# Softmax sums of a fused attention and FFN kernel: reciprocals by VectorE on 128x8 instead of by ScalarE through Ln and Exp

### Which function is being tuned?

```python
xn = layernorm(x)                                   # no gain
# attention: 16 heads of 64, one shared K and V head, causal over 4096 tokens
y = layernorm(xn) * ln_g + ln_b
q, (k, v) = y @ w_q.T, split(y @ w_kv.T)
attn = softmax(causal(q @ k.T * scale))             # row sums divide here
s = layernorm((attn @ v) @ w_out.T) * lno_g + lno_b
# FFN with block-16 FP4 quantised activations and weights (1024 -> 2816 -> 1024)
h = silu(fp4(xn) @ fp4(w_gate).T) * (fp4(xn) @ fp4(w_up).T)
g = silu(fp4(h) @ fp4(w_down).T)
out = x + s * g
```

### Which lines change?

At a pair's end VectorE now copies both banks of ps_o into a buffer U in SBUF (`pv_copy`, two buffers), and the next pair's PV waits for this copy alone. The row of sums of each head is spread by a small transfer over the 128 partitions (`spread_sums`: 512 values to 128x4 for each head), VectorE takes the reciprocal of 128x8 (`recip`), a second transfer stores it in device memory (`store_recip`), a third loads it, repeated over 64 partitions for each head, into rb (`load_recip`), and `norm` multiplies U by rb. ScalarE's `sums` is gone. All these transfers are issued by SyncE, in the plan's order. The plan reckons 7 us from the start of the copy to the spread sums and 9 us from the reciprocal to rb. It also takes transposes of quantised weights ahead of the other background jobs, issues the loads of the gate and up weights behind everything else, and lets ScalarE compute two layernorm factors ahead of one small bias load near the start. A quantisation buffer shrinks to make room for U.

```diff
@@ -24,6 +24,7 @@
 SIXTH_UP = float(np.nextafter(np.float32(1.0 / 6.0), np.float32(1.0)))
 N_CORES = 8
 NB = 6
+NU = 2
 NQOPS = 10
@@ -103,7 +104,7 @@
                 sp.append(("w", j[1] + 4))
             if j[1] == 0:
                 ve.append(("bkv",))
-                ac += [("kvb",), ("A", 2), ("A", 3)]
+                ac += [("A", 2), ("A", 3), ("kvb",)]
         if j == ("WQ", 1):
             ve += [("st", 2), ("st", 3)]
         ve.append(("ev", n))
...
@@ -188,7 +189,7 @@
     def begin(job):
         nonlocal cur
         if not cur:
-            for lst in (urgent, ops, wo, qts):
+            for lst in (qts, urgent, ops, wo):
                 if lst and lst[0] == job:
                     lst.pop(0)
                     break
@@ -216,14 +217,14 @@
         can_qk = qk < NE and steps[qk][0] <= swept and (qk < 2 or at("E", qk - 2) <= t)
         n = 0 if pv == NE else steps[pv][0] * 8 + steps[pv][1]
         can_pv = pv < qk and at("E", pv) <= t and (
-            steps[pv][2] > 0 or n == 0 or at("norm", n - 1) <= t)
+            steps[pv][2] > 0 or n == 0 or at("cp", n - 1) <= t)
         job = None
         m = cur[0] if cur else len(jobs)
         if at("ev", m - 2) <= t - .1:
             if cur:
                 job = jobs[cur[0]]
             else:
-                for lst in (urgent, ops, wo, qts):
+                for lst in (qts, urgent, ops, wo):
                     if lst and ready(lst[0], t):
                         job = lst[0]
                         break
@@ -257,17 +258,12 @@
         return None
     def ac_next(t):
-        nonlocal nGD, nfin, nA, nO, nR, nwo, ex
+        nonlocal nGD, nA, nO, nR, nwo, ex
         if nGD < NS and job_at("ev", "G3", nGD) <= t:
             ac.append(("GD", nGD))
             done[("GD", nGD)] = t + .75
             nGD += 1
             return .6
-        if nfin < 8 * NS and at("PV", pair_last(nfin)) <= t:
-            ac.append(("fin", nfin))
-            done[("fin", nfin)] = t + 1.9
-            nfin += 1
-            return 1.75
         if nA < NT and at("st", nA) <= t:
             ac.append(("A", nA))
             done[("A", nA)] = t + .75
@@ -304,7 +300,21 @@
         return None
     def ve_next(t):
-        nonlocal nnorm, nev, nnb, nst, nap, nob, no1, no2, qc, qi
+        nonlocal ncp, nrc, nnorm, nev, nnb, nst, nap, nob, no1, no2, qc, qi
+        if ncp < 8 * NS and ncp < nnorm + NU and at("PV", pair_last(ncp)) <= t:
+            ve.append(("cp", ncp))
+            done[("cp", ncp)] = t + 1.4
+            done[("d1", ncp)] = t + 7.
+            spev.append((t + 1.3, ("r1", ncp)))
+            ncp += 1
+            return 1.3
+        if at("d1", nrc) <= t:
+            ve.append(("rc", nrc))
+            done[("fin", nrc)] = t + 9.
+            spev.append((t + .2, ("r2", nrc)))
+            spev.append((t + 4., ("r3", nrc)))
+            nrc += 1
+            return .2
         if at("fin", nnorm) <= t:
             s, w = nnorm // 8, nnorm % 8
             if s < 2 or job_at("pe", "OP", 4 * (s - 2) + 3, 1) <= t:
@@ -322,12 +332,6 @@
                 if j[0] == "QT":
                     spev.append((t + d, ("qs", nev)))
                     done[("sto", qjobs[nev])] = t + d + 4.
-
-                    m = qjobs[nev]
-                    if m == n_gu - 1 or m == n_q - 1:
-                        for i in range(6):
-                            spev.append((max(t, at("ev", job_of[("G3", NS - 1)])) + d + 4. + 12. * i,
-                                         ("wg" if m == n_gu - 1 else "wu", i)))
                 nev += 1
                 return d
         if at("GD", nnb) <= t:
@@ -405,6 +409,11 @@
         if pv == NE and no2 == NT and qc == len(calls) and nev == len(jobs) and not qts \
                 and not ops and not cur:
             break
+
+    t_gu = max(at("sto", n_gu - 1), at("ev", job_of[("G3", NS - 1)]))
+    for i in range(6):
+        spev.append((t_gu + 12. * i, ("wg", i)))
+        spev.append((at("sto", n_q - 1) + 12. * i, ("wu", i)))
     sp += [it[1] for it in sorted(spev, key=lambda q: q[0])]
     return dict(steps=steps, NE=NE, calls=calls, pe=pe, ve=ve, ac=ac, sp=sp, jobs=jobs,
                 job_of=job_of, qjobs=qjobs)
...
@@ -532,6 +542,9 @@
             VhX = sba("VhX", [128, NT, 192], BF16)
             QT = sba("QT", [128, 2, 8, 512], BF16)
             expb = sba("expb", [128, NB, 2, 512], BF16)
+            U = sba("U", [128, NU, 2, 512])
+            rs = sba("rs", [128, NU, 8])
+            rr = sba("rr", [128, NU, 8])
         lnrep = AOn[:].rearrange("p a b c -> p (a b c)").bitcast(F32)
         lng = lnrep[:, 0:1024]
...
@@ -752,6 +768,35 @@
                 sp.dma_start(out=dst[:, j0:j0 + nj, :, :],
                              in_=src[:, j0:j0 + nj, :, :]).then_inc(d_wgu[i], 16)
+            def spread_sums(n):
+
+                sp.wait_ge(cp_ve, n + 1)
+                if n >= NU:
+                    sp.wait_ge(rc_ve, n - NU + 1)
+                for h in range(2):
+                    row = 64 * (1 - h)
+                    sp.dma_start(out=rs[:, n % NU, 4 * h:4 * h + 4],
+                                 in_=U[row:row + 1, n % NU, h, :]).then_inc(d_rs[n % NU], 16)
+
+            def store_recip(n):
+                sp.wait_ge(rc_ve, n + 1)
+                if n >= 2:
+
+                    sp.wait_ge(d_rb, 32 * (n - 1))
+                sp.dma_start(out=rr_s[n % 2].rearrange("a (p c) -> p a c", c=4),
+                             in_=rr[:, n % NU, :].rearrange("p (a c) -> p a c", c=4)
+                             ).then_inc(o_rr[n % 2], 16)
+
+            def load_recip(n):
+
+                sp.wait_ge(o_rr[n % 2], 16 * (n // 2 + 1))
+                if n > 0:
+                    sp.wait_ge(aon_ve, n)
+                for h in range(2):
+                    sp.dma_start(out=rb[64 * h:64 * h + 64, :],
+                                 in_=rr_s[n % 2, h:h + 1, :].broadcast_to([64, 512])
+                                 ).then_inc(d_rb, 16)
+
             for it in plan["sp"]:
                 if it[0] == "x":
                     load_x(it[1])
...
@@ -969,16 +1020,32 @@
                                         ors[:, gt % 2:gt % 2 + 1], lnob[:], ALU.mult,
                                         ALU.add).then_inc(st_ve, 1)
+            def pv_copy(n):
+
+                ve.wait_ge(pv_pe, pair_end(n))
+                if n >= NU:
+                    ve.wait_ge(aon_ve, n - NU + 1)
+                ve.tensor_copy(U[:, n % NU, :, :], ps_o[:, 0:2, :]).then_inc(cp_ve, 1)
+
+            def recip(n):
+
+                ve.wait_ge(d_rs[n % NU], 32 * (n // NU + 1))
+                if n >= NU:
+
+                    ve.wait_ge(o_rr[(n - NU) % 2], 16 * ((n - NU) // 2 + 1))
+                ve.reciprocal(rr[:, n % NU, :], rs[:, n % NU, :]).then_inc(rc_ve, 1)
+
             def norm(n):
                 s, w = n // 8, n % 8
-                ve.wait_ge(rb_ac, n + 1)
+                ve.wait_ge(d_rb, 32 * (n + 1))
+                ve.wait_ge(cp_ve, n + 1)
                 if w == 0 and s >= 2:
                     ve.wait_ge(bg_pe, job_of[("OP", 4 * (s - 2) + 3, 1)] + 1)
-                step(ve.tensor_tensor(AOn[0:64, s % 2, w, :], ao0[0:64, :], rb[0:64, :],
-                                      ALU.mult))
-                ve.tensor_tensor(AOn[64:128, s % 2, w, :], ao1[64:128, :], rb[64:128, :],
-                                 ALU.mult).then_inc(aon_ve, 1)
+                step(ve.tensor_tensor(AOn[0:64, s % 2, w, :], U[0:64, n % NU, 0, :],
+                                      rb[0:64, :], ALU.mult))
+                ve.tensor_tensor(AOn[64:128, s % 2, w, :], U[64:128, n % NU, 1, :],
+                                 rb[64:128, :], ALU.mult).then_inc(aon_ve, 1)
             q0 = 0
...
@@ -1212,16 +1283,6 @@
                 ac.wait_ge(gl_ac, s + 1)
                 ac.activation(gl[:], gl[:], AF.Exp, scale=0.5).then_inc(gd_ac, 1)
-            def sums(n):
-
-                ac.wait_ge(pv_pe, pair_end(n))
-                if n > 0:
-                    ac.wait_ge(aon_ve, n)
-                ac.activation(rb[0:64, :], ao0[64:128, :], AF.Ln).then_inc(rl_ac, 1)
-                ac.activation(rb[64:128, :], ao1[0:64, :], AF.Ln).then_inc(rl_ac, 1)
-                ac.wait_ge(rl_ac, 2 * n + 2)
-                ac.activation(rb[:], rb[:], AF.Exp, scale=-1.0).then_inc(rb_ac, 1)
-
             def out_rs(gt):
                 ac.wait_ge(omv_ve, gt + 1)
                 if gt > 0:
...
@@ -1463,7 +1522,7 @@
                 j0 = 128 * max(k - 4 * s, 0)
                 pe.wait_ge(ex_ac, e + 1)
                 if k == 0 and n > 0:
-                    pe.wait_ge(aon_ve, n)
+                    pe.wait_ge(cp_ve, n)
                 pe.matmul(ao0[:, j0:512], VhX[:, k, 0:128], expb[:, e % NB, 0, j0:512],
                           start=(k == 0), stop=(k == kvmax - 1), skip_group_check=True)
                 pe.matmul(ao1[:, j0:512], VhX[:, k, 64:192], expb[:, e % NB, 1, j0:512],
...
```

(24 more changed lines are left out.)

### Where does the old version spend its time?

One profiled execution on the slowest core, in us unless ns is written; L12 is line 12 of the kernel. 1 busy time (PEld: TensorE's weight loads), 2 busy tenths in 40 slices (PEclk: granted clock), 3 DMA queues, 4 the chain that ended last, 5 costly groups with the idle time before them and its releaser, 6 DMA issues.

```text
span 2682.2 us, 41514 instructions; the slowest of 8 cores (2676.4 to 2682.2 us)
## 1 busy us (share of the span) xinstructions
PE 2368.5 (88%) x13128; PEld 993.7 (37%) x13128; DVE 2030.2 (76%) x2364; ACT 1763.5 (66%) x2148; POOL 4.2 (0%) x20
## 2 busy tenths in 40 slices
PE   2888989999899889989988879999999999999997
PEld 1443333333233223322322234444444444444443
DVE  5688786683874982699891178998888888888885
ACT  0567888999999989999999734444444444444442
POOL 0000000000000000000000000000000000000000
PEclk9898999999999989989999889999999999999998
DMA  7411121120220210143222031111111111111111
GB/s 144 126 54 56 52 75 33 56 76 9 76 72 13 83 63 1 54 131 118 69 71 95 5 126 56 55 56 55 56 56 55 43 48 56 56 55 56 48 48 48
DMA packets 53358, 167.85 MB, mean 63 GB/s; under 512 B 6304, under 2 KB 10400, under 8 KB 52000
## 3 DMA queue, kind: packets, MB, share of 16 engines
q1 hardware_dynamic: 52704, 165.17, 19.8%
q10 hardware_dynamic: 448, 0.03, 0.0%
HBM read 122.19 MB, written 42.99 MB: 62 GB/s over the span
## 4 chain that ended last, share of the span: by engine, by line
PE 45%; DVE 29%; issue 14%; ACT 9%; DMA 1%; DVEq 1%; ACTq 1%; POOL 0%; SPq 0%; POOLq 0%
PE ps_o L1467 8%; PE ps_o L1411 7%; PE ps_o L1469 6%; PE ps_a L1450 5%; ACT expb L1246 4%; PE ps_b L1450 4%; DVE hu L1106 4%; DVE hg L1104 4%; PE ps_b L1498 3%; PE ps_b L1501 3%; PE ps_a L1501 2%; PE ps_a L1498 2%; DVE hq L1131 2%; DVE hm L1093 2%; DVE hg L1118 2%
## 5 line engine op out<-in xcount | busy, mean ns | idle before, releaser
L1246 ACT ACTIVATE expb<-ps_a,nbias 128x1024 bf16<-128x1024 f32 x576 | 618.5, 1074 | 80.0 <-PE ps_a L1450 38.9
L1246 ACT ACTIVATE expb<-ps_b,nbias 128x1024 bf16<-128x1024 f32 (+1 forms) x576 | 591.4, 1027 | 49.4 <-PE ps_b L1450 19.6
L1467 PE MATMUL ps_o<-expb,VhX 128*128 128x512 bf16 (+3 forms) x1152 | 442.4, 385 | 8.4 <-DVE AOn L980 6.5
L1469 PE MATMUL ps_o<-expb,VhX 128*128 128x512 bf16 (+3 forms) x1152 | 433.2, 378 | 0.0
L1535 PE MATMUL ps_o<-wd_sb,hqT 128*128 128x512 bf16 x1408 | 310.8, 380 | 1.6 <-ACT hqT L1297 1.6
L1498 PE MATMUL ps_b<-wg_sb,xqF 128*128 128x512 bf16 (+1 forms) x768 | 295.0, 384 | 0.0
L1501 PE MATMUL ps_b<-wu_sb,xqF 128*128 128x512 bf16 (+1 forms) x768 | 292.3, 381 | 0.0
L1498 PE MATMUL ps_a<-wg_sb,xqF 128*128 128x512 bf16 (+1 forms) x768 | 279.7, 364 | 6.6 <-ACT hu L1289 6.6
L1501 PE MATMUL ps_a<-wu_sb,xqF 128*128 128x512 bf16 (+1 forms) x768 | 279.5, 364 | 0.0
L1450 PE MATMUL ps_b<-QT,KT 64*128 64x512 bf16 (+2 forms) x1152 | 218.5, 373 | 59.4 <-ACT expb L1246 53.1
L1450 PE MATMUL ps_a<-QT,KT 64*128 64x512 bf16 (+1 forms) x1152 | 226.0, 386 | 37.4 <-ACT expb L1246 29.8
(11 more groups left out here) (135 smaller groups left out, 3433.5 us busy)
## 6 DMA issues: line engine op xcount, KB each, us to landing
x_t<-L_attn_x SPq DMA_DIRECT2D x32, 512.0 KB, 5.1
xr<-L_attn_x SPq DMA_DIRECT2D x32, 512.0 KB, 4.8
out<-g_sb SPq DMA_DIRECT2D x32, 512.0 KB, 3.0
xv<-L_attn_x SPq DMA_DIRECT2D x30, 512.0 KB, 3.5
qv<-L_ffn_w_gate SPq DMA_DIRECT2D x22, 512.0 KB, 3.6
qv<-L_ffn_w_up SPq DMA_DIRECT2D x22, 512.0 KB, 3.5
qv<-L_ffn_w_down SPq DMA_DIRECT2D x16, 704.0 KB, 4.1
s_s<-st_s SPq DMA_DIRECT2D x32, 256.0 KB, 2.0
```

The lines of the kernel that those rows point to most:

```text
L1246: ac.activation(expb[:, e % NB, :, j0:512], simp[:, :, j0:512], AF.Exp, bias=nbias[:, s % 2, w:w + 1]).then_inc(ex_ac, 1)
L1467: pe.matmul(ao0[:, j0:512], VhX[:, k, 0:128], expb[:, e % NB, 0, j0:512], start=(k == 0), stop=(k == kvmax - 1), skip_group_check=True)
L1469: pe.matmul(ao1[:, j0:512], VhX[:, k, 64:192], expb[:, e % NB, 1, j0:512], start=(k == 0), stop=(k == kvmax - 1), skip_group_check=True).t ...
```

### How long did it take before?

| what | value |
|---|---|
| time, median of 3 runs | 2682.46 us (2681.85 to 2686.99) |
| the profiled execution's own time; its span | 2683.8 us; 2682.2 us |
| spans of the 8 cores | 2676.4 to 2682.2 us |
| TensorE (PE) busy | 2368.5 us, 88% |
| VectorE (DVE) busy | 2030.2 us, 76% |
| ScalarE (ACT) busy | 1763.5 us, 66% |
| DMA, mean | 63 GB/s |

### What happened to the run time?

Run time went down by 3.1%.

The changed kernel took 0.9687 of the time before, with a 95% interval of 0.9669 to 0.9704: about 84 us of 2684.26 us are gone, and the median of all its executions is 2606.7 us.

A forecast was written before the change was run, and what follows sets the result against it. The prediction took ScalarE to set the pace of attention. From 130 us to be had it took 25 for score waits, 20 for the first set and 10 for the last pair, leaving 75 us: 2607 us, range 2570 to 2655 us.

The forecast's parts named there:

- the stretch near the end that the forecast quoted: End of attention before the change: ScalarE busy for 24.99 of 25 us, quoted as a sign that it sets the pace.
- 130 us as the worth of this relief: Attention, ScalarE: 115.9 us of sums operations plus 13.8 us idle just before them, about 130 us to be had.
- 25 us back as waits for TensorE's scores: Attention: TensorE's background work should eat some 25 us of the gain as ScalarE's waits for scores.
- The copy itself: VectorE, each pair's end: a 128x1024 copy of about 1.3 us, some 85 us in 64 pairs, with room for it.
- The last pair's 10 us: End of attention: the last pair's chain of copy, transfers and reciprocal stands open, costing 10 us.
- The first set's 20 us: First set, four steps a pair: the 16 us chain with two buffers allows a pair per about 8 us; costs 20 us.
- the quantised weights would be finished closer to the end of attention: VectorE in attention: some 85 us of added copies finish the quantised weights later, though there is room.
- The way to a slower kernel: VectorE waits some 3 us per pair for late transfers, weights and FFN come late: near 2710 us; chance of slower 0.09.
- the FFN is untouched: FFN, after attention: the change was claimed to leave it as it was; no gain or loss reckoned there.

### Why was the prediction right, and where its sum was not?

- The main cause of the gain is that ScalarE, which sets much of the pace of attention, lost its three operations per pair: with everything else of the change kept and only these put back on ScalarE, the kernel took 2645.97 us in place of about 2600 us, by the ratios 48 us of the 84. Dead work of the same shapes on ScalarE, added to the changed kernel, cost 63 us. The forecast named this cause, and its 2607 us lie within half a per cent of the result. That they lie so near is in part luck: the relief and the transfers, for which the forecast reckoned 75 us, gave 48 us, and gains of 29 and 10 us that it did not reckon with made up the rest. Nor does ScalarE bound attention alone: before the change it was busy for 1273.7 of 1431 us there, TensorE for 1302.0 (with modelled ends), and the stretch near the end that the forecast quoted, 24.99 of 25 us, was a full one: from 1450 to 1525 us it was 69.6 of 75.
- The forecast took 130 us as the worth of this relief and gave 25 us back as waits for TensorE's scores. The first figure holds, though made up otherwise: ScalarE's busy time in attention is 106 us shorter without sums and transfers than with the sums put back (the three operations' durations add up to 121 us, but neighbouring instructions overlap), and 22 us of idle time before the sums go too. The 25 us were too small. Without the transfers about 50 us came back as idle time of ScalarE, 31 us of it before exponentials (79.3 to 110.4 us) and some 18 us before the small layernorm factors, where it waits for VectorE; so the relief is worth 83 us (0.9867 against 0.9558 of the time before). With the transfers the idle time before exponentials is 148.5 us. Before the change it was 129.4 us, so that the rise over the whole change, 19 us, looks like the forecast's 25 us but is made of a gain by the early release and a larger loss.
- The gain that hid this was left out of the forecast: the next pair's PV waits for a copy and no longer for sums and norm. With that and the factor order alone the kernel took 2646.77 us; the factor order by itself took 2673.72 us. So the earlier release of the PSUM banks, with its copy paid, is worth about 29 us. The copy itself was priced rightly, at 1.3 us of VectorE's time; it took 1.22 us.
- The order of ScalarE's factors was not in the sum either. Alone it brings the first exponential from 91.30 to 77.35 us and gives 10 us.
- The chain of transfers was priced at 20 us in the first set, for two buffers, and 10 us behind the last pair. The last pair's 10 us was right (13.8 us from the last PV to the output projection, 4.0 us before). The first set's 20 us was wrong in place: the set's last exponential does come 27 us later with the transfers (140.3 against 113.2 us), but the second set's first one only 5 us later (159.0 against 154.3 us), since that set isn't ready earlier. The other 20 us or so that the transfers cost within attention arise later, mostly after 900 us: without them the kernel took 2564.33 us, 35 us less in all. Which of their waits does it stays open.
- That the quantised weights would be finished closer to the end of attention was wrong: VectorE is through with them at about 1260 us, earlier than before (1418 us), because their transposes now go first (with only the order of work and of the factors changed, it was 1125 us). It bought no time: with early release and factor order the kernel took 2646.77 us under the old order of work and 2645.97 us under the new one, both with the sums on ScalarE.
- The way to a slower kernel, VectorE standing before late transfers, shows as a wait of 76.5 us before norm. Two thirds of it (49.9 us) fall after 1260 us, when the weights are done and VectorE has little else to do.
- That the FFN is untouched was right: from the last set's output projection to the end it took 1155.9 us before and 1156.5 us after.

The account of the 84 us, from the ratios, with the changes made in this order: factor order 10, early release 29, order of work -3 (within the intervals), sums off ScalarE 48, in which the transfers' price of 35 is already paid. By the intervals of the ratios each is uncertain by some 4 to 8 us (an estimate). Made in another order, the changes would share the gain out otherwise: the order of work lost about 10 us while PV still waited for `norm`, and no run had the old order with the sums off ScalarE.

### What carries over to other kernels?

When two engines feed each other step by step, work taken off the fuller one is worth less than it lasts, since part of it turns into waits for the other: here operations of 121 us, which occupied ScalarE for 106 us, were worth 83 us. A change that moves work often moves a release as well; ask what the next owner of a PSUM bank waits for, and put a number on that by itself. A chain of small transfers stands open behind the last piece of work, 10 us here, and is not free in the middle either, about 25 us here.

### What was unexpected in the hardware's numbers?

TensorE's granted clock moved with the length of attention, with no matmul changed. As the mean over attention (1.00 is full speed) it was 0.95 before, 0.95 too with only the order of work and of the factors changed, 0.98 with the early release and ScalarE's sums, 0.98 in the changed kernel, 0.96 with the dead work on ScalarE and 0.99 without the transfers. TensorE's busy time for the same work, some 7,380 matmuls, was 1302.0 us before, 1281.3 us with the early release, 1267.3 us in the changed kernel, 1293.3 us with the dead work and 1256.7 us without the transfers. A single stretch can mislead: from 900 to 1200 us the clock was 0.94 before and 0.98 with the early release, but also 0.97 with only the two orders changed, and that kernel was no faster. How much of the gains of the early release and of the relief of ScalarE is this clock rather than the wait itself was not separated.
